# Softmax weights spread as stacked high and low float32r parts, and first-half scores collected two tiles at a time

### What is the reference?

```python
# x: (4, 1024, 512); 16 heads of 64
q = (x @ WQ_w + WQ_b).reshape(Bx, Lx, nh, d)
k = (x @ WK_w + WK_b).reshape(Bx, Lx, nh, d)
ak = (ax @ WK_w + WK_b).reshape(Bx, 1, nh, d)
av = (ax @ WV_w + WV_b).reshape(Bx, 1, nh, d)
pad_k = jnp.pad(k, ((0, 0), (1, 1), (0, 0), (0, 0)))
k_shift = jnp.stack([pad_k[:, t:Lx + t] for t in range(3)], axis=3)
...
K = jnp.concatenate([akb, k_shift], axis=3)
V = jnp.concatenate([avb, k_shift], axis=3)
scores = jnp.einsum('blhd,blhjd->blhj', q, K) / jnp.sqrt(jnp.float32(d))
alphas = jax.nn.softmax(scores, axis=-1)
att = jnp.einsum('blhj,blhjd->blhd', alphas, V).reshape(Bx, Lx, nh * d)
x = x + att @ WO_w + WO_b
```

### What was edited?

The matrix that spreads the weights becomes float32r and stacks two parts: a strip holds the high part of the weights in its first 16 partitions and the whole minus the high part, signed, in its other 16. For this, VectorE writes the weights of a half three times in place of once, and ScalarE copies the matrix to float32r. The collecting matrix fills all 32 columns of a strip with the 16 heads twice. The first half's products are collected in four batches of two tiles in place of two of four. The first keys and queries are computed in two chunks each, between which warm-up matmuls stand. Both spreads come later in TensorE's order, three output products of the first half move in between those of the second, and the last output tile is finished and stored in two column halves.

```diff
-WARM = 8
-WARM_BETWEEN = 3
+WARM = 10
+WARM_BETWEEN = 2
...
-        group_alpha = sb("group_alpha", [P, TAPS, GT])
+        whole_alpha = sb("whole_alpha", [P, TAPS, GT])
+        group_alpha = sb("group_alpha", [P, TAPS, GT], F32R)
...
-        spread = sb("spread", [P, GROUPS, P])
+        spread = sb("spread", [P, GROUPS, P], F32R)
...
-        ps_o = ps_o0 + ps_k
+        ps_o = [ps_o0[0], ps_q[0], ps_k[0], ps_k[1]]
...
             load(("k", 0))
             load_x(0, 0)
+            load(("q", 0))
             load_x(0, 1)
-            load(("q", 0))
...
-            for c in range(NC):
+
+            first, second = range(KC // 2), range(KC // 2, KC)
+            keys_of(0, 0, first)
+            warm_up(WARM_BETWEEN)
+            queries_of(0, 0, first)
+            warm_up(WARM_BETWEEN)
+            keys_of(0, 0, second)
+            queries_of(0, 0, second)
+            for c in range(1, NC):
                 keys_of(0, c)
-                if c == 4:
-                    for cc in range(4):
+                if c in (3, 5, 7):
+                    for cc in (c - 3, c - 2):
                         collect_scores(0, cc)
                 queries_of(0, c)
...
                 if c == 0:
-                    for cc in range(4, NC):
+                    for cc in (6, 7):
                         collect_scores(0, cc)
...
+                if c == 2:
+                    spread_weights(0)
                 queries_of(1, c)
-                if c == 1:
-                    spread_weights(0)
 
             for c in range(NC):
                 output_of(0, c, 0)
                 if c == 1:
                     collect_scores(1, NC - 1)
-                if c == 5:
-                    spread_weights(1)
+            pe.wait_ge(score_term_ready, 2 * NC)
+            output_of(0, 0, 1)
+            spread_weights(1)
+            for c in range(1, NC - 3):
+                output_of(0, c, 1)
+
+            pe.wait_ge(k_ready, 2 * NC)
+            fill = {1: NC - 3, 3: NC - 2, 4: NC - 1}
             for c in range(NC):
-                output_of(0, c, 1)
-            pe.wait_ge(k_ready, 2 * NC)
-            for c in range(NC):
-                for t in range(2):
-                    output_of(1, c, t)
+                output_of(1, c, 0)
+                output_of(1, c, 1)
+                if c in fill:
+                    output_of(0, fill[c], 1)
...
+            act.wait_ge(spread_in_sb, 16)
+            act.activation(spread[:], spread_raw, ACT.Copy).then_inc(spread_ready, 1)
             exp_of(0)
...
-                dve.tensor_tensor(group_alpha[:], expd[:, 0:TAPS, :], each_tap(inverse[h]),
-                                  ALU.mult).then_inc(group_alpha_ready, 1)
+                dve.tensor_tensor(high_alpha[h].bitcast(F32R), expd[:, 0:TAPS, :], each_tap(inverse[h]), ALU.mult)
+                n = step(dve.tensor_tensor(whole_alpha[:], expd[:, 0:TAPS, :], each_tap(inverse[h]), ALU.mult))
+                dve.wait_ge(dve_step, n)
+
+                dve.scalar_tensor_tensor(group_alpha[:], whole_alpha[:], low_rows, high_alpha[h], ALU.mult,
+                                         ALU.subtract).then_inc(group_alpha_ready, 1)
...
-            add_residual(3)
+            for cols in LAST_COLS:
+                add_residual(3, cols)
...
-        "collect": np.pad(to_head, ((0, 0), (0, STRIP - HEADS))),
-        "spread": np.kron(np.eye(GROUPS), np.pad(to_head.T, ((0, STRIP - HEADS), (0, 0)))).reshape(P, GROUPS, P)
+        "collect": np.concatenate([to_head, to_head, np.arange(P)[:, None] // HEADS % 2], axis=1).astype(np.float32),
+        "spread": np.kron(np.eye(GROUPS), np.concatenate([-to_head.T, to_head.T])).reshape(P, GROUPS, P)
```

More of the change, by code:

```diff
@@ L78 @@
 POOL_LOW = [i for i in SPLIT if i not in DVE_LOW]
+LAST_COLS = (slice(0, C // 2), slice(C // 2, C))
 DVE_SUMS = [(1, NC - 1)]
@@ L125, in build @@
         bq, bk, bv = (biases[:, n, :] for n in range(3))
-        collect = sb("collect", [P, STRIP])
-        spread = sb("spread", [P, GROUPS, P])
+        collect = sb("collect", [P, STRIP + 1])
+        low_rows = collect[:, STRIP:STRIP + 1]
+        spread = sb("spread", [P, GROUPS, P], F32R)
         neg_bk = sb("neg_bk", [P, NC])
@@ L135, in build @@
         key_to_value = sb("key_to_value", [P, NC])
+        spread_raw = value[:, 2:4, :].rearrange("p v n -> p (v n)").rearrange("p (g n) -> p g n", g=GROUPS)
         warm = att0_lo[:, 0, 0:P]
@@ L143, in build @@
         ps_o0 = [ps(f"ps_o{n}", [P, C]) for n in range(2)]
-        ps_o = ps_o0 + ps_k
+        ps_o = [ps_o0[0], ps_q[0], ps_k[0], ps_k[1]]
         logits = [ps_o0[h][:, 0:(TAPS + 1) * GT].rearrange("p (j n) -> p j n", j=TAPS + 1) for h in range(2)]
         inverse = [ps_o0[h][:, (TAPS + 1) * GT:(TAPS + 2) * GT] for h in range(2)]
+        high_alpha = [ps_o0[h][:, (TAPS + 2) * GT:(2 * TAPS + 2) * GT].rearrange("p (j n) -> p j n", j=TAPS)
+                      for h in range(2)]
         cond_row = ps_o0[1][:]
@@ L157, in build @@
         spread_in_sb = sem("spread_in_sb")
+        spread_ready = sem("spread_ready")
         stored = sem("stored")
@@ L261, in _, with three_passes @@
                 if item == ("v", 1):
-                    sp.dma_start(spread[:], spread_in).then_inc(spread_in_sb, 16)
-            for t in range(TILES):
+                    sp.dma_start(spread_raw, spread_in).then_inc(spread_in_sb, 16)
+            for t in range(TILES - 1):
                 sp.wait_ge(out_ready, t + 1)
                 sp.dma_start(out[t], raw_slot(("x", t))).then_inc(stored, 16)
-            sp.wait_ge(stored, 16 * TILES)
+            for n, cols in enumerate(LAST_COLS):
+                sp.wait_ge(out_ready, TILES + n)
+                sp.dma_start(out[TILES - 1][:, cols], raw_slot(("x", TILES - 1))[:, cols]).then_inc(stored, 16)
+            sp.wait_ge(stored, 16 * (TILES - 1 + len(LAST_COLS)))
         @block.tensor
         def _(pe):
[L270 to L279, removed]
+            def three_passes(dst, stat, mov, before=(), ks=range(KC)):
+                for a, b in ((0, 0), (0, 1), (1, 0)):
+                    for k in ks:
+                        for wait in before:
+                            if wait[0] == (a, b, k):
+                                pe.wait_ge(*wait[1:])
+                        mm = pe.matmul(dst, stat[a](k), mov[b](k), start=(a, b, k) == (0, 0, 0),
+                                       stop=(a, b, k) == (1, 0, KC - 1))
                 return mm
@@ L290, in tokens, with keys_of @@
                 return [lambda k, part=part: part[:, h, k, cols] for part in (x_hi, x_lo)]
-            def keys_of(h, c):
+            X_WAITS = [((0, b, k), ready, k + 1) for b, ready in enumerate((x_hi_ready, x_low_ready)) for k in range(KC)]
+            def keys_of(h, c, ks=range(KC)):
                 n = SEQ[h, c]
                 before = []
-                if h == 0:
+                if h == 0 and ks[0] == 0:
                     pe.wait_ge(w_hi_ready, SPLIT.index(("k", c)) + 1)
@@ L298, in keys_of @@
                 if n == 0:
-                    before += [((0, b, k), ready, k + 1) for b, ready in enumerate((x_hi_ready, x_low_ready))
-                               for k in range(KC)]
+                    before += X_WAITS
                 if n >= 2:
@@ L305, in keys_of, with queries_of @@
                 dst = ps_k[n % 2][:, 0:XCOLS if h == 0 else HALF]
-                chunks = (range(0, KC // 2), range(KC // 2, KC)) if n == 0 else (range(KC),)
-                three_passes(dst, weights("k", c), tokens(h, cols), before, chunks).then_inc(k_done, 1)
-            def queries_of(h, c):
+                mm = three_passes(dst, weights("k", c), tokens(h, cols), before, ks)
+                if ks[-1] == KC - 1:
+                    mm.then_inc(k_done, 1)
+            def queries_of(h, c, ks=range(KC)):
                 n = SEQ[h, c]
                 before = []
-                if h == 0:
+                if h == 0 and ks[0] == 0:
                     pe.wait_ge(w_hi_ready, SPLIT.index(("q", c)) + 1)
@@ L317, in queries_of @@
                 cols = slice(1, HALF + 1) if h == 0 else slice(0, HALF)
-                three_passes(ps_q[n % 2][:, 0:HALF], weights("q", c), tokens(h, cols), before).then_inc(q_done, 1)
+                mm = three_passes(ps_q[n % 2][:, 0:HALF], weights("q", c), tokens(h, cols), before, ks)
+                if ks[-1] == KC - 1:
+                    mm.then_inc(q_done, 1)
             def collect_scores(h, c):
@@ L329, in collect_scores @@
                 for g in range(GROUPS):
-                    mm = pe.matmul(logits[h][g * STRIP:(g + 1) * STRIP, 0:taps], collect[:], src[:, 0:taps, group(g)],
+                    mm = pe.matmul(logits[h][g * STRIP:(g + 1) * STRIP, 0:taps], collect[:, 0:STRIP], src[:, 0:taps, group(g)],
                                    start=c == 0, stop=c == NC - 1)
@@ L335, in spread_weights @@
                 if h == 0:
-                    pe.wait_ge(spread_in_sb, 16)
```

(25 more changed lines are left out.)

### What did one profiled run look like?

One profiled execution on the slowest core, in us unless ns is written; L12 is line 12 of the kernel. 1 busy time (PEld: TensorE's weight loads), 2 busy tenths in 40 slices (PEclk: granted clock), 3 DMA queues, 4 the chain that ended last, 5 costly groups with the idle time before them and its releaser, 6 DMA issues.

```text
span 93.5 us, 1676 instructions; the slowest of 8 cores (92.2 to 93.5 us)
## 1 busy us (share of the span) xinstructions
PE 86.6 (93%) x651; PEld 76.1 (81%) x651; DVE 59.1 (63%) x92; ACT 34.5 (37%) x82; POOL 53.2 (57%) x58
## 2 busy tenths in 40 slices
PE   5979999999999999989999899999978999999960
PEld 4658999997999995979998499979648888888830
DVE  1065044422228999974979988985771986888750
ACT  6253865675368110093555203340020023235000
POOL 0050699998919000049899999999000497895000
PEclk9999999999999999999999999999999999999998
DMA  1979998999995663975722000000079500000235
GB/s 44 287 148 284 322 304 234 259 209 260 309 320 202 212 170 131 287 276 153 148 99 96 0 0 7 0 0 0 0 137 209 110 0 4 0 0 0 110 115 223
DMA packets 7448, 13.25 MB, mean 142 GB/s; under 512 B 1040, under 2 KB 1040, under 8 KB 7440
## 3 DMA queue, kind: packets, MB, share of 16 engines
q1 hardware_dynamic: 6912, 12.10, 44.6%
q0 software_dynamic: 528, 1.05, 6.1%
HBM read 12.10 MB, written 1.05 MB: 141 GB/s over the span
## 4 chain that ended last, share of the span: by engine, by line
PE 69%; DVE 17%; DMA 4%; ACT 3%; issue 3%; SPq 0%; DVEq 0%
PE ps_k L277 20%; PE ps_q L277 19%; PE ps_o L330 4%; PE ps_k L357 4%; PE ps_k L354 4%; PE ps_k L353 4%; DMA x_raw<-in_xT 4%; DVE raw L532 3%; PE ps_o L353 3%; PE ps_o L357 3%; PE ps_o L354 3%; PE ps_s L341 2%; DVE x_raw L503 2%; PE ps_s L343 2%; DVE att_lo L524 2%
## 5 line engine op out<-in xcount | busy, mean ns | idle before, releaser
L512 DVE SCALAR_TENSOR_TENSOR value_term<-keys,key_to_value,ps_s 128x768 f32<-128x768 f32 x16 | 15.9, 1007 | 3.4 <-PE ps_s L343 3.4
L622 POOL TENSOR_TENSOR wk_lo<-raw,wk_hi 128x512 fp32r<-128x512 f32 x8 | 10.3, 1288 | 11.1 <-ACT wk_hi L404 11.1
L622 POOL TENSOR_TENSOR wo_lo<-raw,wo_hi 128x512 fp32r<-128x512 f32 x8 | 10.4, 1308 | 10.6 <-ACT wo_hi L404 10.6
L629 POOL TENSOR_TENSOR pair_value<-value_term 128x256 f32<-128x256 f32 x15 | 11.2, 746 | 8.2 <-DVE value_term L512 8.2
L636 POOL TENSOR_TENSOR value<-pair_value,value_term 128x256 f32<-128x256 f32 x15 | 11.8, 789 | 2.3 <-DVE wk_lo L524 0.5
L428 ACT ACTIVATE keys<-ps_k,neg_cond_key 128x257 f32<-128x257 f32 (+1 forms) x16 | 7.6, 477 | 11.8 <-PE ps_k L277 11.8
L503 DVE SCALAR_TENSOR_TENSOR score_terms_apart<-ps_q,biases,keys 128x768 f32<-128x768 f32 x8 | 8.1, 1012 | 5.7 <-PE ps_q L277 5.6
L277 PE MATMUL ps_k<-x_hi,wk_hi 128*128 128x258 f32 (+1 forms) x64 | 11.1, 295 | 0.5 <-ACT x_hi L411 0.5
L277 PE MATMUL ps_k<-x_lo,wk_hi 128*128 128x258 f32 (+1 forms) x64 | 11.1, 295 | 0.1
L277 PE MATMUL ps_q<-x_hi,wq_hi 128*128 128x256 f32 x64 | 10.9, 294 | 0.0
L277 PE MATMUL ps_k<-x_hi,wk_lo 128*128 128x258 f32 (+1 forms) x64 | 10.9, 291 | 0.0
(11 more groups left out here) (62 smaller groups left out, 147.1 us busy)
## 6 DMA issues: line engine op xcount, KB each, us to landing
raw<-in_wk SPq DMA_DIRECT2D x8, 256.0 KB, 6.0
raw<-in_wq SPq DMA_DIRECT2D x8, 256.0 KB, 5.9
raw<-in_wv SPq DMA_DIRECT2D x8, 256.0 KB, 5.5
raw<-in_wo SPq DMA_DIRECT2D x8, 256.0 KB, 4.5
x_raw<-in_xT SPq DMA_DIRECT2D x4, 258.0 KB, 5.1
raw<-in_x SPq DMA_DIRECT2D x4, 256.0 KB, 3.1
raw<-in_bo POOLq DMA_DIRECT2D x1, 1024.0 KB, 10.1
out<-raw SPq DMA_DIRECT2D x4, 256.0 KB, 2.1
```

Of the source, the lines that this page charges most:

```text
L512: dve.scalar_tensor_tensor(value_term[:, n % V_SLOTS], window(c, h), key_to_value[:, c:c + 1], alpha, ALU.add, ALU.mult).then_inc(value_te ...
L622: pool.tensor_tensor(w_lo[w][:, c, :], raw_slot(item), w_hi[w][:, c, :].bitcast(F32), ALU.subtract).then_inc(w_low_pool, 1)
L629: pool.tensor_tensor(pair_value[:, n % PAIRS, :], own[:, 0, :], own[:, 1, :], ALU.add).then_inc(pair_ready, 1)
```

### How long did it take before?

| | |
|---|---|
| time, median of 2 runs | 95.44 us (95.29 to 95.59) |
| the profiled execution's own time | 95.27 us |
| span of that execution, slowest core | 93.5 us |
| PE busy | 86.6 us (93%) |
| PEld busy | 76.1 us (81%) |
| DVE busy | 59.1 us (63%) |
| ACT busy | 34.5 us (37%) |
| POOL busy | 53.2 us (57%) |

### Faster or slower?

Slower: a run takes 0.96% more time than it did.

The changed kernel takes 96.44 us (median of 17 runs; the kernel before 95.29 us over 15 runs beside them). The ratio is 1.0096, 95% interval 1.0069 to 1.0123: about 1% slower, where 2% faster was forecast.

What follows compares the result with a forecast made beforehand. TensorE, busy 93% of the span, was taken as the bound. Savings of 0.3 + 1.0 + 1.4 = 2.7 us, counted as 1.7 after gaps, plus 0.3 at the end gave 2.0 us: 93.4 us, range 92.3 to 95.0.

Steps and rivals of the forecast that it cites:

- the same wait of 0.4 us for the fourth product tile: First half: VectorE limits behind the spread, so TensorE waits longer for this product; 0.3 us counted, not 1.4.
- The spread was to cost 0.5 us: Each spread of the weights on TensorE: 0.5 us in float32r against 1.97 in float32, 1.4 us saved per half.
- The fourth product was to start 0.3 us sooner: Gain counted in the first half, where VectorE is the limit behind the spread: 0.3 us.
- The start was rightly taken as even: Kernel start: one more warm-up matmul between the chunks against an earlier use of the queries' weights, no net gain.
- the values of the second half, foreseen 1.0 us sooner: Second half: values move up only by the 1.0 us that alpha is there sooner.
- close up by another 0.7 us: Second half's output products: 2.7 us sooner unhindered, but small gaps open behind the values, so 1.7 us counted.
- The last addition in two column halves: End of the kernel: the last residual addition, half of two in 1.37 us, is cut in two and gives 0.3 us.
- The pace of the values: Second half: values come one tile per 1.66 us, against 1.4 us of output products per tile.
- the end of the waits for the weights: Second half: TensorE's 1.0 us wait closes, as the spread stands three output products later, behind about 2 us of work.
- its 1.4 us in the first half: First half's spread: 1.4 us saved on TensorE, of which only 0.3 us counts because VectorE is the limit.
- a slower case of 96.2 us: First half's softmax 0.7 us longer and reordered start delay score products, spread matmuls no shorter: about 96.2 us; slower, chance 0.05.

### Why was the prediction wrong?

The forecast was 93.4 us, 2% faster; it came out 1% slower, 96.44 against 95.29 us. The main cause is the clock of TensorE. The change lets TensorE arrive 1.2 us earlier at the fourth score product of the second half, which VectorE has not finished, and the wait there grows from 0.4 to 1.8 us on every core. Behind it, on the one core of eight that fell in the profiled execution, the granted clock was 0.52 over 3.3 us, which is the 1.2 GHz level for nearly all of them. The mean clock of about 0.98 that one such fall gives stands on 40 of 96 core spans; those cores have a median span of 94.0 us, the others 92.45 us. With 8 cores and 40/96 each, all escape only (56/96)^8 = 1.3% of the time if they fall independently, so practically every execution pays. Filling the wait with six matmuls whose result nobody reads, and nothing else, took the kernel to 94.97 us, and none of 80 core spans had a mean clock near 0.98.

**The step that failed.** The prediction said that TensorE "would meet the same wait of 0.4 us for the fourth product tile, only longer, so there I count 0.3 us and not 1.4". The wait was foreseen, and priced as lost gain only. What its length does to the matmuls behind it was not asked, although every core meets it and one of eight is enough. It cost about 1.4 us through the clock (the ratio to the kernel before went from 1.0096 to 0.995 when the wait was filled). The idle time itself was the other part of the miss: with the fourth product collected one tile later, so that TensorE does useful work there, the kernel took 93.31 us, another 1.7 us less. In the kernel before, the longest waits inside the dense part were 1.0 and 0.4 us and 2 of 96 core spans were at the low mean clock; with the spread in float32r as the only change to it, a wait of 1.7 us appeared at the second spread, the clock fell there on two of the eight profiled cores, and 6 of 16 core spans had a mean clock of 0.98. With the first spread put back behind tile 1's queries, there were two waits, of 0.6 and 0.4 us, in its place, none of 24 core spans fell, and the kernel took 94.2 us. Whether the length of one wait decides or the idle time of a whole stretch is not separated by these runs.

**The rest of the sum.** With the wait filled by idle matmuls, the kernel gained 0.4 us (95.40 to 94.97) where 2.0 was foretold. Term by term, from medians over the eight cores of one profiled execution, whose spans differ by 0.7 us (92.95 to 92.25):

- The spread was to cost 0.5 us in place of 1.97. It costs 0.83: four matmuls of 128 columns take 0.40 us and four of 64 columns 0.43, so half the columns saved nothing. From the ready weights to the first values 1.3 us pass in place of 2.16. Saved: 0.85 us for the chain through VectorE, of which the two extra passes take 0.7 back.
- The fourth product was to start 0.3 us sooner. With the wait filled it starts 0.1 us later (52.06 to 52.16). The start was rightly taken as even (10.84 to 10.59), but collecting the first half's products in four batches of two puts three batches, in place of one, ahead of the second half: its keys start at 34.19 in place of 32.96 us. The batch behind them is shorter in return, but VectorE's softmax comes 0.4 us later all the same (first half's weights at 41.09 before, 41.48 with the wait filled). The prediction left the batches out of the sum. That they cause the 0.4 us is read from the order of the work; no run changes them alone.
- So the values of the second half, foreseen 1.0 us sooner, start at 71.88 against 71.91 us: no gain at all. With the fourth product collected one tile later and nothing else changed they start at 70.34 us, 1.6 us sooner than before, so it was still this product that held them.
- The outputs behind them were to close up by another 0.7 us. They did: from the start of the values to the last matmul it is 17.1 us in place of 17.7.
- The last addition in two column halves was to give 0.3 us. It gave nothing: from the last matmul to the end of the span it is 3.3 us in the kernel before, 3.3 us with the wait filled and 3.5 us in the changed kernel.

**What was right.** The pace of the values (1.66 us per tile) and the end of the waits for the weights (1.4 us before, none after) came as read from the rows. That TensorE could not use its 1.4 us in the first half was right in the changed kernel. But the reason, that VectorE is the limit behind the spread, held for one product only: with that product collected one tile later TensorE does not wait there, and the kernel takes 93.3 us, 2.4% faster than before (interval 1.8 to 3.0%). That this is the forecast's 93.4 us is partly luck: the values came 1.6 us sooner in place of the 1.0 that was counted, and the cut last addition gave nothing in place of 0.3.

The prediction also named a slower case of 96.2 us, close to the 96.44 that came out, and that closeness is luck too. It was to come from late score products and from a spread without shorter matmuls. The fourth product was only 0.2 us late, and the spread took 0.83 us in place of 1.97; the clock was not part of it.

### What carries over to other kernels?

A wait of a dense TensorE is not priced by its length alone. When a change makes TensorE faster ahead of a point where it must wait for another engine, list each remaining wait and how long it becomes; one long wait can cost as much again in half-speed matmuls, while two waits of 0.6 and 0.4 us cost no core its clock here. On several cores, look at the mean clock of every core in many executions: a fall that hits 4 cores in 10 here hit every execution, and one profiled execution can look as quick as before.

### What did the runs show of the hardware?

A wait of 1.83 us was followed by the lower clock on one core and not on seven others of the same execution, all with the same wait to 0.03 us; over all executions it is about 4 in 10. After it, the clock stayed low for about 3.4 us although TensorE was busy throughout, then came back by itself (granted 0.52 over 52.0 to 55.3 us, 0.98 over 55.3 to 60.0). With waits of 1.0 us or less in the dense part it was rare: 2 of 96 core spans before, none of 24 with waits of 0.6 and 0.4 us. A wait of 1.1 us left all eight profiled cores at the full clock, one of 1.7 us lowered it on two of the same eight. Eight weight-spreading matmuls of 128 and 64 columns took 0.83 us in float32r and 1.97 us (as sixteen instructions) in float32, a factor of 2.4. In float32r the four of 128 columns took 0.40 us and the four of 64 columns 0.43.
